# Transformer block with a mixture of experts on one core: the last batch's second layer norm, router and routing table step by step among the shared expert's tiles, and its weight pieces first

## What was changed

- Order of the weight pieces: the halves of w1 and w3 that hold the shared expert come first (h = 1, then h = 0). Before the tiles ACT and DVE split pieces 0, 1, 4, 5 and 2 (before: 0 to 5, then 6 right at the first step and 7 at step 0). Pieces 6, 3 and 7 are staged later and split by ACT in four parts each, one per step, at steps 9 to 12, 14 to 17 and 20 to 23; DVE takes the lo part of piece 3 at steps 24 to 27, POOL that of 6 after 10 shared additions and of 7 after the zero rows.
- LN2 of the last batch: one of its four 128-token rows per step, at steps -3 to 0 (before: all at once ahead of the tiles). DVE's wait for the gates, which a transfer brings, moves from step 0 to before step -3.
- Router and table: their pieces move from steps 0 to 9 to steps 0 to 24; the indices that POOL's scatter waits for are made at step 16 (before: 6), and the table's columns in five pieces at steps 17 to 21 (before: all at step 7).
- PSUM: these use bank 5 of their own; t2 has one bank (4) instead of two, and the PE waits that kept banks 3, 6 and 7 apart go.

```diff
-              for k in range(KK) for h in range(2)]
+              for h in (1, 0) for k in range(KK)]
...
-        STAGE_OF = [0, 1, 0, 1, 2, 0, 1, 2]
-        STAGED = [16, 16, 32, 32, 16, 48, 48, 32]
+        STAGE_OF = [0, 1, 1, 0, 2, 0, 2, 2]
+        STAGED = [16, 16, 32, 48, 16, 32, 32, 48]
+        PARTS = 4
...
 (SP)
-            for n in (2, 3, 5, 6):
-                sp.wait_ge(piece_lo_set, {2: 1, 3: 2, 5: 3, 6: 4}[n])
-                if n == 5:
-                    ...
-                    for r in range(UNR):
-                        load_shared(r)
-                stage_piece(n)
+            sp.wait_ge(piece_lo_set, 1)
+            stage_piece(5)
+            sp.wait_ge(piece_lo_set, 2)
+            stage_piece(2)
+            sp.wait_ge(head_projected, B * NH)
+            sp.wait_ge(shared_rows_stored, 16 * B)
+            for r in range(UNR):
+                load_shared(r)
             sp.dma_start(gates[:, :, :], ...).then_inc(gates_loaded, 16)
             sp.wait_ge(down_lo_set, 1)
             sp.wait_ge(own_lo_set, 1)
-            stage_piece(7)
+            stage_piece(6)
...
             for n in range(UNR, NSH):
                 sp.wait_ge(tile_transposed, n - UNR + 1)
+                if n == 12:
+                    sp.wait_ge(down_lo_set, 2)
+                    sp.wait_ge(own_lo_set, 2)
+                    stage_piece(3)
+                if n == 24:
+                    sp.wait_ge(down_lo_set, 3)
+                    stage_piece(7)
...
 (POOL)
             down_lo(4)
+            down_lo(5)
             inverse_std(2 * B - 1)
-            for n in range(5, len(P2)):
-                down_lo(n)
-            for n in range(5):
+            for n in range(10):
                 shared_add(n)
+            down_lo(6)
             begin_scatter(B - 1)
...
             end_scatter(B - 1)
+            down_lo(7)
...
 (ACT)
-            for n in (2, 4, 3, 5):
+            for n in (4, 5, 2):
                 weights_hi(n)
...
             def ahead(g):
-                if g == -3:
-                    weights_hi(6)
-                if g == 0:
-                    for m in range(2):
-                        rows_hi(2 * B - 1, m)
-                    weights_hi(7)
-                if g == 3:
+                if g in (1, 4):
+                    rows_hi(2 * B - 1, g // 4)
+                if g == 8:
                     router_exps(B - 1)
+                if 9 <= g < 9 + PARTS:
+                    weights_hi_part(6, g - 9)
+                if 14 <= g < 14 + PARTS:
+                    weights_hi_part(3, g - 14)
+                if 20 <= g < 20 + PARTS:
+                    weights_hi_part(7, g - 20)
...
 (DVE)
-            for n in range(4):
-                weights_lo(n)
+            weights_lo(0)
+            weights_lo(1)
+            own_lo(4)
+            own_lo(5)
+            weights_lo(2)
             residual(B - 1)
-            own_lo(4)
...
             statistics(2 * B - 1, (B - 1) * TT)
-            modulate_last(B - 1)
-            own_lo(5)
+            dve.wait_ge(gates_loaded, 16)
...
             def ahead(g):
-                if g == 0:
-                    for m in range(2):
-                        rows_lo(2 * B - 1, m)
-                    dve.wait_ge(gates_loaded, 16)
-                if g == 2:
+                if -3 <= g < -3 + TT:
+                    modulate_last(B - 1, g + 3)
+                if g in (2, 5):
+                    rows_lo(2 * B - 1, g // 3)
+                if g == 7:
                     router_logits(B - 1)
-                if g == 4:
+                if g == 9:
                     router_choice(B - 1)
+                if g == 10:
                     router_weights(B - 1)
-                if g == 5:
-                    router_marks(B - 1, 0)
-                    router_marks(B - 1, 1)
+                if g in (11, 12):
+                    router_marks(B - 1, g - 11)
+                if g == 13:
                     router_hot(B - 1)
-                if g == 6:
+                if g == 15:
                     expert_rows(B - 1)
                     router_rows(B - 1)
+                if g == 16:
                     router_idxs(B - 1)
-                if g == 7:
+                if g == 17:
                     dve.wait_ge(running_counts, B + 1)
-                    table_columns()
-                if g == 9:
+                    table_counts()
+                if g == 18:
+                    table_tiles()
+                if g == 19:
+                    table_bases()
+                if g == 20:
+                    table_experts()
+                if g == 21:
+                    table_starts()
+                if g == 23:
                     table_rows()
+                if 24 <= g < 24 + PARTS:
+                    weights_lo_part(3, g - 24)
...
 (PE)
                         if n == 0:
-                            pe.wait_ge(piece_lo_set, 4)
-                        if n == 11:
-                            pe.wait_ge(table_step, TABSTEPS)
+                            pe.wait_ge(piece_lo_set, 2)
+                        if n == NSH:
+                            pe.wait_ge(piece_lo_set, 3 + PARTS)
...
-                            last = nc.tensor.transpose(ps[0:HI, 4 + m % 2, k * 128:(k + 1) * 128],
+                            last = nc.tensor.transpose(ps[0:HI, 4, k * 128:(k + 1) * 128],
...
-                        if n < 2:
-                            pe.wait_ge(rows_t_lo, (2 * B - 1) * 2 + n + 1)
-                        if n == 2:
-                            pe.wait_ge(route_step, (B - 1) * ROUTE + 1)
-                        if n == 6:
-                            pe.wait_ge(running_counts, B + 1)
```

More of the change, by code:

```diff
@@ L340, in rows_bank @@
         def rows_bank(n, m):
-            return m if n == 0 else 6 + m if n == 2 * B - 1 else 7 - m
+            return m if n == 0 else 5 if n == 2 * B - 1 else 7 - m
         def stages(u, r, routed=None):
@@ L361, in run_tiles, with route_bank @@
                 tile_step(g // UNR, g % UNR)
+        def route_bank(b):
+            return (LG_BANK, R_BANK) if b < B - 1 else (5, 5)
         def pst1(m):
@@ L366, in pst2 @@
         def pst2(m):
-            return ps[0:HI, 4 + m % 2, 0:2 * 128].rearrange("p (k t) -> p k t", k=2)
+            return ps[0:HI, 4, 0:2 * 128].rearrange("p (k t) -> p k t", k=2)
         def carrier():
@@ L438, in stage_piece @@
                 if n < 2 * KK:
-                    src = w13_t[n // 2, :, (n % 2) * w:(n % 2 + 1) * w]
+                    h = 1 - n // KK
+                    src = w13_t[n % KK, :, h * w:(h + 1) * w]
                 else:
@@ L452, in _ @@
             stage_piece(4)
-            for n in (2, 3, 5, 6):
-                sp.wait_ge(piece_lo_set, {2: 1, 3: 2, 5: 3, 6: 4}[n])
-                if n == 5:
-                    sp.wait_ge(head_projected, B * NH)
-                    sp.wait_ge(shared_rows_stored, 16 * B)
-                    for r in range(UNR):
-                        load_shared(r)
-                stage_piece(n)
+            sp.wait_ge(piece_lo_set, 1)
[6 more added lines that the diff above has]
+                load_shared(r)
             sp.dma_start(gates[:, :, :], mscr[:, 5 * D:6 * D].unsqueeze(0).to_broadcast([128, B, D])).then_inc(gates_loaded, 16)
@@ L634, in down_lo @@
                 own = w - D if n < 2 * KK + 2 else w
-                pool.wait_ge(piece_hi_set, n - 2 * KK + 1)
+                pool.wait_ge(piece_hi_set, {4: 1, 5: 2, 6: 2 + PARTS, 7: 2 + 2 * PARTS}[n])
                 pool.wait_ge(head_projected, B * NH)
@@ L659, in _ @@
                 if j % 2:
-                    shared_add(5 + j // 2)
+                    shared_add(10 + j // 2)
             pool.wait_ge(table_step, 2)
@@ L666, in _ @@
                 if e % 2:
-                    shared_add(5 + TT + e // 2)
+                    shared_add(10 + TT + e // 2)
             end_scatter(B - 1)
-            for n in range(5 + TT + NE // 2, NSH):
+            down_lo(7)
+            for n in range(10 + TT + NE // 2, NSH):
                 shared_add(n)
@@ L803, in _, with weights_hi_part @@
                 attention(b)
-            for n in (2, 4, 3, 5):
+            for n in (4, 5, 2):
                 weights_hi(n)
-            def ahead(g):
-                if g == -3:
-                    weights_hi(6)
-                if g == 0:
-                    for m in range(2):
-                        rows_hi(2 * B - 1, m)
-                    weights_hi(7)
-                if g == 3:
-                    router_exps(B - 1)
+            def weights_hi_part(n, q):
+                hi, lo, p, w = P2[n]
+                c = slice(q * w // PARTS, (q + 1) * w // PARTS)
+                st = STAGE[STAGE_OF[n]][0:p, c]
+                act.wait_ge(piece_loaded[STAGE_OF[n]], STAGED[n])
+                if n < 2 * KK:
+                    nc.scalar.activation(hi[:, c], st, ACT.Copy, scale=WSCALE).then_inc(up_hi_set, 1)
+                else:
```

(81 more changed lines are left out.)

## The program it belongs to

```python
h = layernorm(x) * (1 + ca) + sa
x = x + ga * attention(h)                 # 16 heads, 4 key/value heads, causal
h = layernorm(x) * (1 + cb) + sb          # "LN2"
probs = softmax(h @ gate_w.T)             # router over 15 experts
weights, indices = top_k(probs, 2)
y = sum_i swiglu(h, w1[i], w3[i], w2[i]) * combine[:, i]    # routed experts, 256 -> 176 -> 256
z = swiglu(h, sw1, sw3, sw2)              # shared expert, same sizes, every token
x = x + gb * (y + z)
```

## Baseline

| what | us |
|---|---|
| median of 3 timed runs | 1461.56 (1459.78 to 1464.06) |
| the profiled execution's own time | 1466.69 |
| its span in the trace | 1465.1 |
| PE busy in the span | 1320.1 (90%) |
| DVE / ACT / POOL busy | 1258.8 / 802.8 / 910.8 |
| stretch 1150 to 1170: PE busy, granted clock | 4.02 of 20, 0.50 |
| stretch 1170 to 1210: PE busy, granted clock | 26.5 of 40, 0.90 and 0.78 |
| stretch 1250 to 1400: PE busy, granted clock | 150.0 of 150, 1.00 |

### Profiler output for the unedited kernel

The page is one execution under the profiler, slowest core; times in us unless marked ns, Lnnn a source line. Parts: engine busy times, 40 slices in busy tenths (PEclk is TensorE's granted clock), DMA queues, the critical chain, the costliest instruction groups (busy, mean ns, idle before and its releaser), DMA issues. The chain is left out here.

```text
span 1465.1 us, 29331 instructions
## 1 busy us (share of the span) xinstructions
PE 1320.1 (90%) x9791; PEld 904.8 (62%) x9791; DVE 1258.8 (86%) x2874; ACT 802.8 (55%) x2213; POOL 910.8 (62%) x1108
## 2 busy tenths in 40 slices
PE   2779999999999999999999999999999469999960
PEld 0346666666666666666666666666666347888840
DVE  5888789899989989998999899898886566999967
ACT  3248636843882586368538834873685544444420
POOL 1465458657856774787479567747875555456555
PEclk7899999999999999999999999999999789999985
DMA  6350131124103310411241033004231614344437
GB/s 241 101 158 1 26 85 37 34 59 101 45 5 98 77 34 16 116 44 34 50 105 31 24 94 80 26 9 116 51 121 64 191 62 117 100 127 130 124 113 265
DMA packets 78654, 121.30 MB, mean 83 GB/s; under 512 B 11711, under 2 KB 49730, under 8 KB 77388
## 3 DMA queue, kind: packets, MB, share of 16 engines
q1 hardware_dynamic: 66604, 96.18, 24.2%
q0 software_dynamic: 7680, 19.06, 3.8%
q10 hardware_dynamic: 4224, 4.19, 0.8%
HBM read 49.96 MB, written 29.57 MB: 54 GB/s over the span
## 5 line engine op out<-in xcount | busy, mean ns | idle before, releaser
L563 POOL TENSOR_TENSOR pr<-pr,rinv 128x512 f32<-128x512 f32 (+3 forms) x512 | 368.9, 750 | 182.2 <-DVE rinv L979 182.2
L553 POOL TENSOR_TENSOR rot<-rot,rt 128x512 f32<-128x512 f32 x160 | 208.8, 1310 | 190.2 <-DMA rt<-rot 189.4
L725 ACT ACTIVATE pr<-ps,negm 128x512 f32<-128x512 f32 (+3 forms) x512 | 270.8, 548 | 49.3 <-DVE negm L974 49.2
L732 ACT ACTIVATE pt_hi<-ps 128x512 f16<-128x512 f32 (+1 forms) x384 | 175.1, 530 | 101.4 <-PE ps L1429 100.3
L711 ACT CAST qk_hi<-rot 128x512 f16<-128x512 f32 x160 | 99.5, 622 | 233.8 <-POOL rot L553 233.7
L974 DVE TENSOR_REDUCE negm<-ps 128x1 f32<-128x512 f32 (+3 forms) x512 | 222.7, 481 | 0.0
L985 DVE SCALAR_TENSOR_TENSOR pt_lo<-ps,pt_hi 128x512 f16<-128x512 f32 (+1 forms) x384 | 215.4, 594 | 7.6 <-ACT pt_hi L732 4.9
L956 DVE TENSOR_TENSOR rot<-ps,ropes 128x1024 f32<-128x1024 f32 x160 | 194.6, 1221 | 27.3 <-PE ps L1327 20.6
L1429 PE MATMUL ps<-ident,pr 128*128 128x128 f32 x1280 | 164.1, 275 | 8.2 <-DVE pt_lo L985 7.4
L1325 PE MATMUL ps<-qk_hi 128*128 128x512 f16 (+3 forms) x512 | 154.9, 303 | 12.2 <-ACT pr L725 10.1
L1325 PE MATMUL ps<-pt_hi,v_hi 128*128 128x512 f16 (+3 forms) x512 | 154.2, 301 | 0.2 <-DVE run L1130 0.2
(11 more groups left out here) (206 smaller groups left out, 3103.1 us busy)
## 6 DMA issues: line engine op xcount, KB each, us to landing
rt<-rot SPq DMA_DIRECT2D x320, 128.0 KB, 2.3
xt<-expert_in SPq DMA_DIRECT2D x80, 130.0 KB, 2.1
yk<-results SPq DMA_DIRECT2D x16, 512.0 KB, 6.6
stage<-w_t SPq DMA_DIRECT2D x4, 1408.0 KB
expert_in<-hm_b SPq DMA_DIRECT2D x8, 512.0 KB, 5.4
xt<-expert_in SPq DMA_DIRECT2D x32, 128.0 KB, 2.4
out<-yo ACTq DMA_DIRECT2D x8, 512.0 KB, 5.3
rows_b<-mod_rows SPq DMA_DIRECT2D x8, 384.0 KB, 3.9
```

The costliest lines, as they stand in the source:

```text
L553: nc.gpsimd.tensor_tensor(rt1[:, r, :], rt1[:, r, :], rt2[:, r, :], ALU.subtract).then_inc(qk_rotated, 1)
L563: last = nc.gpsimd.tensor_tensor(p, p, rinv[:, slot, i:i + 1].to_broadcast([128, w]), ALU.mult)
L725: nc.scalar.activation(pr[:, slot, P_AT[i]:P_AT[i] + w], ps[:, bank, col:col + w], ACT.Exp, bias=negm[:, slot, i:i + 1], accum_out=rsum[:, ...
L732: nc.scalar.activation(pt_hi[:, h % 2, at:at + w], ps[:, bank, 0:w], ACT.Copy, scale=PSCALE).then_inc(probs_t_hi, 1)
```

## Forecast, written ahead of the run

Gates were to bound the first product (1159.5 us), then steps the indices (1204) and POOL's chain the routed start (1242); first routed result at 1253 against 1260.6, about 7 us gained: 1455 us, range 1446 to 1464.

## Measured

The kernel now needs 0.77% less time.

The changed kernel takes 1449.78 us (median of 4 runs, 1448.15 to 1452.06) against 1461.41 us before; the ratio is 0.9923 with a 95% interval of 0.9908 to 0.9938, that is 11.3 us less (9.1 to 13.4). Span of the profiled execution: 1448.5 us.

The account below looks back on a forecast made before the run.

Parts of the forecast that it names:

- The first product: PE's first expert product after attention: set by the gates' transfer, landing near 1157 us; at about 1159.5, 6.5 us earlier.
- The steps from there to the indices: From the first product until step 16: some 9 us lost, indices near 1204 us, later than 1195.5 before.
- The price of the steps: Steps above 1.99 us: half clock at first, exponentials' table loads (1.28 us), ACT and DVE portions (0.7 to 1.8).
- POOL's chain: After the indices: about 33 us for scatters and zero rows, 4 more until the first routed tile lands, near 1242.
- The routed tiles: End of the kernel: first routed result at about 1253 us against 1260.6, the steady rest as before.
- The slower outcome: Steps among the router average 2.9 us, indices near 1217, routed tiles start no earlier: 1467 us; chance of slower 0.13.

## Looking back

### Why the prediction was right, and which term was too large

The main cause of the measured 11.3 us is that two blocks of work which stopped PE were cut into pieces of one step each. One is the splitting of the weight pieces 6 and 7 by ACT, ahead of the first tile and in step 0: with this alone taken out of there in the kernel before, and POOL's share of the two pieces moved behind its scatter, the time fell by 8.6 us. The other is the routing table's columns on DVE, which stopped PE for 5.27 us and left it at the lower clock until 11 us after the stop: with these alone cut, and the table's rows moved four steps later, the time fell by 5.1 us. Both together, without the rest of the change, gave 13.3 us, and the whole change beside them 12.4, which is the same within the intervals. So the rest (order of the other pieces, layer norm and router step by step, a PSUM bank of their own) adds nothing measurable to the two; without them it was not run.

The forecast was 1455 us with a range of 1446 to 1464, and 1449.8 was measured. The range holds the time of the kernel before too, so that the number lies in it says little; the forecast gain was 7 us, the measured one 11.3. The path it was added up from can be judged step by step:

- The first product, then held up by ACT's splits, was to wait for the gates and come 6.5 us earlier: right. It came 6.3 us earlier, and 8.0 in a second trace of the changed kernel; DVE had waited 5.41 and 3.33 us for the gates.
- The steps from there to the indices were to lose some 9 us, so that the indices come later than before: right. Forecast were 59.2 us after attention; measured were 58.5, and 56.7 in the second trace.
- The price of the steps was put down to the shares of ACT and DVE and to half a clock at first: right, but the gain in them was never named. The forecast read the start of the tiles and the chain on POOL, and not the 5.27 us that PE stood at the table, the 3.05 us behind step 0, or the low clock behind both. In the kernel before, PE was busy without a stop from 1210 us to the routed tiles, though POOL's chain had ended at 1232.84: PE's own steps set the routed start there, and the two blocks had made them late. The sum holds this gain only because it sets a new routed start, found from POOL's chain, against the old one of the trace; that the time fell inside the range is in part luck.
- POOL's chain was to hold up the routed start: right in kind, too large. This is the term that was mis-sized: about 33 us for scatters and zero rows, and 4 more until the first routed tile has landed. Measured were 28.0 and 4.1. The 33 came from 37.3 us before less "about 4" of waits for results, which were 3.0; it kept the gaps ahead of the zero-row stores, about 6.5 us in all, and these were gone in the changed kernel. So PE stood 2.29 us at the first routed tile, the routed results began 5.3 us earlier than forecast, and that is about the distance of 1449.8 from 1455.
- The routed tiles were to run as before: right, 204.7 us from the first result to the end against 204.5.

The slower outcome needed steps of 2.9 us among the router; from first product to indices they were 43.6 us for some 18 steps, 2.4 each. Its sum was off as well: 18 steps of 2.9 us from a first product at 1159.5 end near 1212, not near 1217.

What stays open: why the gaps ahead of the zero-row stores went, and how much the late indices cost. With the indices made at step 16 PE waits 2.29 us for a load and DVE is held for 2.77 us; made at step 6, with the same two blocks cut, neither is seen, and the span counted from attention's end is 1.6 to 2.3 us shorter; but that traced execution was 1.8 us faster than its kernel's median, and in the timed runs the difference of 0.9 us is within the intervals. With four additions moved ahead of the scatter POOL's chain took 3.3 us less, but it began later in the traced execution and ended no earlier, so that run did not show the chain's price.

### What to carry to other kernels

Look for the single blocks on a helper engine that are longer than the slack of one step (here 4 to 6 us against a step of 1.99): they cost their idle time and then the slow clock behind it, and cutting them into one piece per step gives the clock back and part of the idle time, without any work less. Price such blocks one by one, by moving each alone in the old kernel, since parts of a large change may give nothing. And when a chain is pushed later to make room, count what it shares with the engine that it now meets: here POOL's additions and DVE's operations.

### What the runs showed of the hardware

DVE operations with both inputs in SBUF were held while POOL worked, and one that read PSUM was not. With POOL's 4.05 us operation running, a DVE operation on a weight piece took 4.34 us instead of 0.88 and ended 0.75 us after it; in the same 4 us one that read a product from PSUM and one operand from SBUF took 0.41 as ever. The Trainium skill, "SBUF — State Buffer", section "SBUF: two separate sides", says that a DVE operation with two SBUF inputs and a GpSimd operation that reads SBUF contend for one port pair, and that whichever starts first holds it for its whole instruction. These rows agree with it. In the changed kernel a one-column operation took 2.77 us during seven additions on POOL of about 0.7 us each, where its median in the kernel before was 0.15; so it was held past several of them.

A pair of zero-row stores with an addition on POOL took 1.78 us in the changed kernel and 2.4 us in the kernel before, with a gap of about 0.6 us before the second store, for the same instructions. In the kernels made from the one before both paces stand in one trace: with the two blocks cut the first four pairs follow each other in 1.8 to 1.9 us, and the last four in 2.4 to 2.5. Why was not tried.

After the stop of 5.27 us the granted clock was at 0.50 until 11 us after PE had begun again. Behind stops of 0.7 to 0.9 us at the router's steps it stayed at 1.00 in two executions of the changed kernel and fell to 0.50 for about 3 us in two of its variants, whose stops there were alike.
